# TensorE's program as a loop of six pairs on fixed slots, with ScalarE copying the main weights into a ring

**Trace summary.** One profiled execution on the slowest core, in us unless ns is written; L12 is line 12 of the kernel. 1 busy time (PEld: TensorE's weight loads), 2 busy tenths in 40 slices (PEclk: granted clock), 3 DMA queues, 4 the chain that ended last, 5 costly groups with the idle time before them and its releaser, 6 DMA issues.

```text
span 289.8 us, 18036 instructions
## 1 busy us (share of the span) xinstructions
PE 268.4 (93%) x7492; PEld 161.6 (56%) x7492; DVE 194.3 (67%) x1108; ACT 206.3 (71%) x598; POOL 195.9 (68%) x293
## 2 busy tenths in 40 slices
PE   7999989989998989999899998999999999989942
PEld 2335655655655556666566665666666555656620
DVE  0970576766766667777667776667777666767766
ACT  2978867768866867787767777777877866877720
POOL 9902866767766777776667766777776665757770
PEclk9999999999999999999999999999999999999995
DMA  5952977766776777777667776777777866765000
GB/s 194 313 195 81 271 206 215 190 195 196 217 198 193 202 192 218 217 226 217 188 196 218 227 225 172 209 215 221 227 228 208 226 198 190 210 183 182 7 0 9
DMA packets 38240, 55.60 MB, mean 192 GB/s; under 512 B 4240, under 2 KB 37904, under 8 KB 38032
## 3 DMA queue, kind: packets, MB, share of 16 engines
q1 hardware_dynamic: 37872, 54.15, 64.1%
q10 hardware_dynamic: 288, 0.32, 0.3%
HBM read 54.19 MB, written 0.26 MB: 188 GB/s over the span
## 4 chain that ended last, share of the span: by engine, by line
PE 86%; ACT 4%; issue 4%; DVE 3%; DMA 2%; DVEq 0%
PE z_ps L293 29%; PE w_ps L338 25%; PE x_ps L315 16%; PE s_ps L361 6%; PE x_ps L361 6%; ACT wm L398 3%; DVE goods L446 3%; PE s_ps L293 2%; DMA act<-w_outer 2%; ACT wxd L398 1%; ACT act L410 1%; PE x_ps L271 1%; PE z_ps L258 0%; PE w_ps L278 0%; PE w_ps L361 0%
## 5 line engine op out<-in xcount | busy, mean ns | idle before, releaser
L410 ACT ACTIVATE act<-z_ps,bias 128x200 f32<-128x200 f32 x448 | 149.6, 439 | 55.9 <-PE z_ps L293 55.8
L446 DVE CUSTOM_DVE_ANT_0 goods<-s_ps,goods 128x200 f32<-128x200 f32 x252 | 81.8, 362 | 37.5 <-PE w_ps L361 37.5
L228 POOL TENSOR_SCALAR top<-whole,consts 128x200 bf16<-128x200 f32 x64 | 50.1, 782 | 67.5 <-DVE whole L438 67.4
L293 PE MATMUL z_ps<-goods,wm 32*32 32x200 f32 x3584 | 91.9, 354 | 2.8 <-issue 2.6
L293 PEld LDWEIGHTS z_ps<-goods,wm 32*32 32x32 f32 x3584 | 57.9, 145 | 24.2 <-issue 17.5
L446 DVE CUSTOM_DVE_ANT_0 goods<-x_ps,goods 128x200 f32<-128x200 f32 x128 | 41.7, 363 | 34.5 <-PE s_ps L361 34.2
L315 PE MATMUL x_ps<-goods,wx 128*32 128x200 f32 x1024 | 58.1, 334 | 3.3 <-issue 2.4
L338 PE MATMUL w_ps<-act,consts 128*32 128x200 f32 x1024 | 57.3, 339 | 2.0 <-DVE out_stage L446 1.4
L232 POOL TENSOR_SCALAR mid<-rest,consts 128x200 bf16<-128x200 f32 x64 | 50.1, 783 | 6.3
L361 PE MATMUL s_ps<-stack,pick_sb 64*128 64x200 bf16 x252 | 43.8, 254 | 1.9 <-DVE out_stage L446 1.5
L315 PEld LDWEIGHTS x_ps<-goods,wx 128*32 128x32 f32 x1024 | 35.5, 109 | 14.3 <-issue 5.9
(11 more groups left out here) (43 smaller groups left out, 187.2 us busy)
## 6 DMA issues: line engine op xcount, KB each, us to landing
goods<-goods_t SPq DMA_DIRECT2D x256, 200.0 KB, 3.0
act<-cand_r SPq DMA_DIRECT2D x1, 1024.0 KB, 5.3
act<-cand_u SPq DMA_DIRECT2D x1, 256.0 KB, 2.7
out_t<-out_stage SPq DMA_DIRECT2D x4, 64.0 KB, 2.5
consts<-small ACTq DMA_DIRECT2D x1, 164.5 KB, 5.3
act<-w_outer ACTq DMA_DIRECT2D x1, 144.0 KB, 5.5
pick_sb<-pick SPq DMA_DIRECT2D x1, 128.0 KB, 2.6
```

What stands on the lines that cost most here:

```text
L228: nc.gpsimd.tensor_scalar(top[:, :], whole[:, q % 2, :], m1, None, ALU.mult).then_inc(part_step, 1)
L293: last = nc.tensor.matmul(z_bank(p, r)[32 * c:32 * c + 32, N * s:N * s + N], wm[32 * r:32 * r + 32, u // RUN, :, u % RUN], goods[32 * r:32 ...
L410: last = nc.scalar.activation(act[:, p % A_SLOTS, r, N * s:N * s + N], z_bank(p, r)[:, N * s:N * s + N], ACT.Sigmoid, bias=bias[:, r, p, s ...
L446: last = nc.vector.tensor_tensor_reduce(goods[:, q % G_SLOTS, v, :], s_bank(q, f, s)[:, N * i:N * i + N], goods[:, q % G_SLOTS, v, :], 1.0 ...
```

**Timings so far.**

- time, median of 3 runs: 294.63 us (294.57 to 295.82)
- the profiled execution: time, span: 291.83 us, 289.8 us
- busy in the span: PE, PEld, DVE, ACT, POOL: 268.4, 161.6, 194.3, 206.3, 195.9 us
- matmul records of PE from 60 to 120 us: 1612
- matmul records of PE from 180 to 240 us: 1709
- granted TensorE clock from 10 to 280 us: 1.00 of full speed
- instruction queue q8: 59 packets, 0.97 MB
- chain of waits: PE, ACT, issue, DVE, DMA: 86%, 4%, 4%, 3%, 2%

**Computes.**

```python
# goods [2048, 200, 32], cand [2048, 32], W1 [1088, 36], b1 [36], W2 [36, 1], b2 [1], all float32
outer = jnp.einsum('bi,bnj->bnij', cand, goods).reshape(B, N, K * K)
h1 = jnp.concatenate((broadcast(cand), goods, outer), axis=-1)
act = jax.nn.sigmoid(h1 @ W1 + b1)
weight = act @ W2 + b2
out = jnp.sum(goods * weight, axis=1)          # [2048, 32]
```

**Patch.** TensorE's program runs the first four pairs as before and then ten turns of a loop over six pairs. Slots of goods go from seven to six, and every buffer that the loop touches has a place that depends on the pair's number modulo six; a register holds the pair's number and another the count of loads that is waited for, and the waits in the loop compare with these registers. Semaphores are split or merged so that one register serves all: `products` of a pair now waits once, at its head, for the first three of the four groups of sigmoids of the pair before. From the fifth pair on the main weights come from a ring of six pairs in SBUF: ScalarE, after its nine sigmoids, copies the weights of the pair two ahead (128x256 elements) out of the big table, in which neighbouring columns of a unit lie 16 elements apart, into the ring, in which they are neighbours. The extra weights (`wx`) become a ring too, laid out by GpSimd three pairs at a time.

```diff
-G_SLOTS = 7
+RING = 6
+TURNS = 10
+FILL = PAIRS - RING * TURNS
+G_SLOTS = RING
...
-WX_CHUNK = 8
-WX_AHEAD = 2
+WX_CHUNK = 3
+WX_AHEAD = RING // WX_CHUNK
...
-        wx = sb("wx", [P, UNITS // 2, 3, 16])
+        wx = sb("wx", [P, RING * 4, 3, 16])
+        wm_ring = sb("wm_ring", [P, RING, PAIR_U, HM])
...
+        POOLED_FROM = [[LAG - 1, LAG - 1], [LAG, LAG]]
+        STACK_FROM = LAG - 1
...
+            def weights(slot, row, v):
+                rows = slice(row, row + 32)
+                if slot >= FILL:
+                    return wm_ring[rows, slot % RING, v, :]
+                return wm[rows, (PAIR_U * slot + v) // RUN, :, (PAIR_U * slot + v) % RUN]
+            def products(p, slot, loaded):
+                pe.wait_ge(pick_loaded, 16)
+                pe.wait_ge(goods_loaded[slot % G_SLOTS], loaded)
+                if slot >= 1:
+                    pe.wait_ge(z_read, p)
                 for s in range(2):
                     for r in range(4):
-                        if s == 0 and p >= 1 and r < 3:
-                            pe.wait_ge(act_done, 4 * (p - 1) + r + 1)
                         for c in range(4):
-                            u = PAIR_U * p + 4 * s + c
-                            last = nc.tensor.matmul(z_bank(p, r)[32 * c:32 * c + 32, N * s:N * s + N],
-                                                    wm[32 * r:32 * r + 32, u // RUN, :, u % RUN],
-                                                    goods[32 * r:32 * r + 32, p % G_SLOTS, 4 * s + c, :],
+                            last = nc.tensor.matmul(z_bank(slot, r)[32 * c:32 * c + 32, N * s:N * s + N],
+                                                    weights(slot, 32 * r, 4 * s + c),
+                                                    goods[32 * r:32 * r + 32, slot % G_SLOTS, 4 * s + c, :],
                                                     start=True, stop=True)
                         if s == 1:
                             last.then_inc(z_done, 1)
-            def products_x(p, s):
-                if s == 0:
-                    if p == 0:
-                        pe.wait_ge(bias_kept, 2)
-                    if p % WX_CHUNK == 0:
-                        pe.wait_ge(wx_step, laid_out(p // WX_CHUNK))
-                    if p >= 1:
+            def products_x(p, slot):
+                if slot == 0:
+                    pe.wait_ge(bias_kept, 2)
+                    pe.wait_ge(wx_laid, 1)
+                elif slot % WX_CHUNK == 0:
+                    pe.wait_ge(wx_laid, p)
+                if slot >= LAG:
+                    pe.wait_ge(pooled[0][0], p)
+                elif slot >= 1:
+                    pe.wait_ge(actx_done, p)
+                for s in range(2):
+                    for c in range(4):
+                        left = wx[:, 4 * (slot % RING) + c, s:s + 2, :].rearrange("p b m -> p (b m)")
+                        last = nc.tensor.matmul(x_ps[32 * c:32 * c + 32, 0:N], left,
+                                                goods[:, slot % G_SLOTS, 4 * s + c, :], start=s == 0, stop=s == 1)
+                last.then_inc(x_done, 1)
...
+            def row_sums(p, slot):
+                a = (slot - 1) % A_SLOTS
+                if slot < LAG or slot == PAIRS:
+                    pe.wait_ge(actx_done, p)
+                if slot >= LAG + 1:
+                    pe.wait_ge(pooled[1][1], p)
+                elif slot >= 2:
+                    pe.wait_ge(w_kept, p - 1)
...
+            pair, loaded = pe.alloc_register("pair"), pe.alloc_register("loaded")
+            pe.reg_mov(pair, FILL)
+            pe.reg_mov(loaded, 64)
+            with pe.Fori(0, TURNS):
+                for slot in range(FILL, FILL + RING):
+                    p = pe.snap(pair, min_val=FILL, max_val=PAIRS - 1)
+                    products(p, slot, pe.snap(loaded, min_val=64, max_val=64 * (TURNS + 1)))
+                    spread(p, slot, 0)
+                    row_sums(p, slot)
+                    products_x(p, slot)
+                    spread(p, slot, 1)
+                    pe.reg_add(pair, pair, 1)
+                    if slot == RING - 1:
+                        pe.reg_add(loaded, loaded, 64)
+            row_sums(PAIRS, PAIRS)
+            for p in range(PAIRS, PAIRS + LAG):
+                spread(p, p, 0)
+                spread(p, p, 1)
...
+            def to_ring(p):
+                first = p * PAIR_U % RUN
+                if p >= FILL + RING:
+                    sc.wait_ge(z_done, 4 * (p - RING + 1))
+                units = wm[:, p * PAIR_U // RUN, :, first:first + PAIR_U]
+                nc.scalar.activation(wm_ring[:, p % RING, :, :], units.rearrange("j h u -> j u h"), ACT.Identity)
...
-                    last.then_inc(act_done, 1)
+                    if r == 2:
+                        last.then_inc(z_read, 1)
                 sc.wait_ge(x_done, p + 1)
                 nc.scalar.activation(actx[:, p % A_SLOTS, :], x_ps[:, 0:N], ACT.Sigmoid,
                                      bias=biasx[:, p:p + 1]).then_inc(actx_done, 1)
+                if FILL <= p + 2 < PAIRS:
+                    to_ring(p + 2)
```

More of the change, by code:

```diff
@@ L137, in build @@
         wx_step = sem("wx_step")
+        wx_laid = sem("wx_laid")
         wb_made = sem("wb_made")
@@ L143, in build @@
         x_done = sem("x_done")
-        act_done = sem("act_done")
+        z_read = sem("z_read")
         actx_done = sem("actx_done")
@@ L148, in build @@
         part_step = sem("part_step")
+        stack_made = sem("stack_made")
         s_done = sem("s_done")
-        pooled = sem("pooled")
+        pooled = [[sem(f"pooled{f}{s}") for s in range(2)] for f in range(2)]
         block = ctx.enter_context(nc.Block())
@@ L160, in kept @@
             return sum(OWNER[j][y] == e for j in range(i + 1) for y in range(4) if j < i or y <= x)
-        def laid_out(k):
-            return 1 + 4 * (k + 1)
+        POOLED_FROM = [[LAG - 1, LAG - 1], [LAG, LAG]]
+        STACK_FROM = LAG - 1
         @block.sync
@@ L181, in in_iteration @@
                 if j == 2:
-                    sp.wait_ge(act_done, 4 * i + 1)
+                    sp.wait_ge(z_done, 4 * i + 4)
                 if j == 3:
-                    sp.wait_ge(act_done, 4 * i + 3)
+                    sp.wait_ge(z_read, i + 1)
             for p in range(PAIRS):
@@ L188, in _ @@
                     if p >= G_SLOTS:
-                        sp.wait_ge(pooled, 4 * (p - G_SLOTS) + j + 1)
+                        f, s = divmod(j, 2)
+                        sp.wait_ge(pooled[f][s], POOLED_FROM[f][s] + p - G_SLOTS + 1)
                     if p > AHEAD:
@@ L201, in _ @@
                                  out_stage[:, first:first + PAIR_U * STORE]).then_inc(out_stored, 16)
-            sp.wait_ge(pooled, 4 * PAIRS)
+            for f in range(2):
+                for s in range(2):
+                    sp.wait_ge(pooled[f][s], POOLED_FROM[f][s] + PAIRS)
             first = PAIR_U * (PAIRS - STORE)
@@ L211, in lay_out @@
             def lay_out(k, r):
-                of = slice(4 * WX_CHUNK * k, 4 * WX_CHUNK * (k + 1))
+                pairs = min(WX_CHUNK, PAIRS - WX_CHUNK * k)
+                of = slice(4 * WX_CHUNK * k, 4 * (WX_CHUNK * k + pairs))
+                to = 4 * WX_CHUNK * (k % WX_AHEAD)
                 rows = slice(32 * r, 32 * r + 32)
-                nc.gpsimd.tensor_copy(wx[rows, of, 0::2, HX * r:HX * r + HX], wxd[rows, of, :, :]).then_inc(wx_step, 1)
-                pool.wait_ge(wx_step, 4 * k + r + 2)
+                laid = nc.gpsimd.tensor_copy(wx[rows, to:to + 4 * pairs, 0::2, HX * r:HX * r + HX], wxd[rows, of, :, :])
+                if r < 3:
+                    laid.then_inc(wx_step, 1)
+                    pool.wait_ge(wx_step, 3 * k + r + 2)
+                else:
+                    laid.then_inc(wx_laid, pairs - (k == 0))
+                    pool.wait_ge(wx_laid, WX_CHUNK * k + pairs - 1)
             pool.wait_ge(wx_step, 1)
@@ L228, in _ @@
                 nc.gpsimd.tensor_scalar(top[:, :], whole[:, q % 2, :], m1, None, ALU.mult).then_inc(part_step, 1)
-                pool.wait_ge(part_step, 4 * q + 1)
+                pool.wait_ge(part_step, 3 * q + 1)
                 nc.gpsimd.tensor_tensor(rest[:, :], whole[:, q % 2, :], top[:, :], ALU.subtract).then_inc(part_step, 1)
-                pool.wait_ge(part_step, 4 * q + 2)
+                pool.wait_ge(part_step, 3 * q + 2)
                 nc.gpsimd.tensor_scalar(mid[:, :], rest[:, :], m2, None, ALU.mult).then_inc(part_step, 1)
-                pool.wait_ge(part_step, 4 * q + 3)
+                pool.wait_ge(part_step, 3 * q + 3)
                 if q >= 2:
                     pool.wait_ge(s_done, 2 * (q - 1))
[L237 to L242, removed]
+                nc.gpsimd.tensor_tensor(stack[:, q % 2, :], rest[:, :], mid[:, :], ALU.subtract).then_inc(
+                    stack_made, STACK_FROM + 1 if q == 0 else 1)
+                k = q // WX_CHUNK + 2
+                if k * WX_CHUNK < PAIRS:
```

(83 more changed lines are left out.)

**Outcome.** The kernel now needs 7.3% less time.

The changed kernel took 273.83 us (median of four runs, 272.63 to 275.21) against 295.23 us (294.57 to 296.09): a ratio of 0.9275, 95% interval 0.9221 to 0.9329. It is faster by 21.4 us. The profiled execution of the changed kernel was the longest of its four (275.21 us, span 273.4 us) and that of before the shortest of its four (291.83 us, span 289.8 us), so the two spans are only 16.4 us apart.

What follows compares the result with a forecast made beforehand. TensorE was taken to bound the kernel, its chain of waits running through matmuls almost everywhere. The sum was 294.6 less 20, less 2, plus 3, about 276 us, with an 80% range of 264 to 299 us.

Steps and rivals of the forecast that it cites:

- the 24 us between: TensorE's 64 pairs: about 260 us against 236 without gaps, taken for late instructions; the loop removes 18 to 22 us.
- Six pairs, some 91 KB, stay: TensorE's loop body: if its six pairs of instructions stay with the engine, most of the gaps go.
- the strongest way to the other side: TensorE's loop: each jump waits 1 to 2 us, register waits add 0.1 to 0.3 a pair; about 310 us; slower 0.24.
- Products may lose 0.2 to 0.4 us of their 1.30: TensorE's products: the ring speeds up weight loads, 145 ns against 109 for neighbouring columns; 0.2 to 0.4 us less a pair.
- The 2 us in the sum: The sum's "less 2"; the prediction says the ring brings little, 0 to 5 us.
- a loss through ScalarE: ScalarE's sigmoids and copy take as long as TensorE's pair, and products wait for six sigmoids, so the ring brings little.
- ScalarE becomes the second limit: ScalarE per pair: sigmoids of 2.65 and 0.43 us plus a copy of 0.45 to 0.6 make 3.55 to 3.7 us.
- Register waits and ten jumps: TensorE's loop: waits against registers and ten jumps back add some 3 us.

**Why the prediction was right in its sum, and which steps missed.**

The main cause of the measured gain is that TensorE's instructions are no longer fetched while it works. The changed kernel took 273.83 us against 295.23. With its loop written out as a straight line, and everything else of the change kept, it took 290.52 us: the instruction queue moved 59 packets again in place of 11, and gaps of 0.3 to 1.0 us in which TensorE waits for nothing visible stood in the chain again. So some 16 us are the loop's (16.7 by the medians, though the straight line's runs spread from 286.45 to 294.83 us; 16.3 by the traces, in which the 60 pairs took 239.4 us as a straight line and 223.1 us as a loop). Another 3 to 4 us of the 60 pairs (242.8 us before) are the turning of the weights, by which a pair without a gap takes 3.63 us in place of 3.69: with the ring left unturned the kernel took 277.95 us.

1. The 64 pairs take some 260 us where 64 of 3.69 us, the time of one without a gap, would be 236; the 24 us between are late instructions, and a loop whose body stays with the engine saves 18 to 22 of them. Right in mechanism, and near in size. In the 60 pairs that became the loop they were 21.4 us, and 21.6 us in the straight line with the ring; in the loop the 60 pairs took 5.3 us more than 60 of 3.63, of which the jumps back are 2.7 and a longer first turn some 2. So without the jumps some 19 us of lateness went. The chain puts only 4% of its 289.8 us, 12 us, down to issue, but a gap costs more than the piece that bears this name: the pair with a gap of 1.00 us took 5.04 us, 1.35 more than one without. Cutting the loads of goods to an eighth showed that instructions are late in the main because of that traffic: the straight line of before fell from 296.97 to 281.30 us with the same 59 packets, while the loop with the same cut took 272.70 us where it had 273.83. In the trace 12.6 of the 21.4 us went and 8.8 stayed. Each packet took some 1.1 us with and without the traffic, so where it delays them isn't shown.
2. Six pairs, some 91 KB, stay. This was the open assumption, and it held: 11 packets, 0.18 MB. With a body of twelve pairs it did not hold, and the kernel took 325.07 us. That is the strongest way to the other side that the prediction named, at about 310 us: the instructions don't stay and each jump back waits for them. Its mechanism is real, but a jump back then costs 6.3 to 7.2 us of standing still and not 1 to 2, over four jumps. The six pairs are what decides the sign.
3. Products may lose 0.2 to 0.4 us of their 1.30 by the faster weight loads. Missed in size. The load fell from 145 to 103 ns, as expected from the other loads' 109, but products only to 1.24 us; the loads run beside the matmuls, which may be why (argued, not shown). With the ring left unturned products took 1.30 us and the kernel 277.95 us. The term came out at 0.06 us a pair, some 4 us in all by the chain. The 2 us in the sum, near it as they are, are luck: they came out of two errors that nearly cancelled, a gain of 0.2 to 0.4 us a pair and a loss through ScalarE that took most of it back.
4. ScalarE becomes the second limit at 3.55 to 3.7 us a pair. The copy took 0.70 us, more than the 0.45 to 0.6 of the forecast, yet ScalarE's cycle is 3.51 us, since each record overlaps the one before. It is 0.12 us short of TensorE's 3.63. ScalarE was busy for 56.7 of 60 us, 95%; leaving the copies out after the first six made that 47.6, and gave 275.30 us and still 3.63 us a pair: the copy costs nothing. This step failed as a statement on what bounds; ScalarE is near the limit but not on the path.
5. Register waits and ten jumps take some 3 us. Right: a turn takes 22.08 us where six pairs of 3.63 make 21.78, so 0.30 us for each of the jumps back, of which there are nine, 2.7 us. Waits against registers show no price of their own in the chain: a pair without a gap takes 3.63 us with registers and, in the straight line, with constants. Not forecast was the first turn, 24.2 us, some 2 us longer than the others; packets of instructions still come in there.
6. Not forecast, and small: the first 36 us became 1.7 us and the end 1.6 us longer. With the loop written out, `products` of the fifth pair start at 34.71 us, where they started at 34.02 before and at 35.69 in the changed kernel. The two share the same instructions up to there, with the merged wait by which `products` can't start before six sigmoids of the pair before are through. Such a group of six stands three times in the chain of the straight line between 20 and 34 us, and once in that of before. So 0.7 us come with the new instructions, and 1.0 us with the lower granted clock told of below. In the closing sums TensorE's `spread` stands in the chain five times where it stood three times; why was not asked.

**What to carry to other kernels.**

Look in the profile at how many packets the instruction queue moves, and at the gaps put down to issue on the engine that bounds the kernel: where a stream of data runs beside the fetching, a loop that fits can be worth more than faster weight loads, here some 16 of 295 us against 3 to 4. Check that it fits, by the bytes that one repetition of the straight line fetches: at 91 KB a turn paid 0.30 us, at 182 KB some 7 us, and the kernel took 325.07 us, where the straight line took 290.52. An engine that is 95% busy may still be off the path; take the work away and look before it is blamed.

**What was unexpected of the hardware.**

A jump back to a body that doesn't stay makes two waits, 4.37 and 2.81 us at the first, with three matmul records between them; the second comes though the DMA engines are all but idle (0.10 and 0.02 of the time). The body of twelve pairs fetched 68 packets where the straight line fetched 59, so that about two packets at each of the four jumps served nothing (an inference from the two counts).

After the first stage the granted clock of the changed kernel's profiled execution fell, though TensorE was busy at 0.86 to 1.00 of the time there:

```profile
18.00:19.00 1.00, 0.86 (x12) 0.18 (x8) 1.00 (x3) 1.00 (x3) 0.00 (x0) 1.00 0.25 80
19.00:20.00 1.00, 1.00 (x8) 0.00 (x0) 0.73 (x2) 0.55 (x1) 0.00 (x0) 1.00 0.06 21
20.00:21.00 1.00, 1.00 (x20) 0.41 (x16) 0.00 (x0) 0.44 (x1) 0.00 (x0) 0.68 0.00 0
21.00:22.00 1.00, 1.00 (x40) 0.70 (x39) 0.28 (x1) 0.25 (x1) 0.00 (x0) 0.50 0.00 0
```

The kernel before runs the same instructions there (eight matmuls of 128x512 elements and sixteen small ones) and had 1.00. From 24 to 25 us it was 1.00 again. The changed kernel with its loop written out had 1.00 there as well, and so had two runs that keep the loop, the one with the ring left unturned and the one with light loads; the run without the later copies had 0.50 there. So this isn't the loop's doing; what sets it was not found.
